# Negative maxima copied into the score banks by ScalarE for seven of nine key tiles

**Profiler page.** How to read it: one execution, slowest core, us unless ns; L and a number is a source line. 1 busy time by engine, 2 the same in 40 slices (tenths; PEclk the granted TensorE clock), 3 DMA queues, 4 the chain that set the end, 5 groups by cost and what they waited for, 6 DMA issues and landing times. The chain is left out here.

```text
span 1559.4 us, 24540 instructions
## 1 busy us (share of the span) xinstructions
PE 1329.7 (85%) x8338; PEld 822.5 (53%) x8349; DVE 976.3 (63%) x1750; ACT 677.7 (43%) x898; POOL 709.2 (45%) x323
## 2 busy tenths in 40 slices
PE   5969999999999999999999999979997676689008
PEld 4645555555555555555555555547665454468008
DVE  5265565566656656556556556573886789466884
ACT  5224343444443443444434334335554533347653
POOL 3316667577576675676676666632001322100100
PEclk9969999999999999999999999989998988799559
DMA  5420000000000000000000000032002000000001
GB/s 201 178 57 1 16 15 0 15 15 0 15 15 0 15 15 14 1 15 15 0 15 15 0 17 1 1 107 75 1 1 94 1 1 1 1 0 0 0 0 55
DMA packets 38122, 38.49 MB, mean 25 GB/s; under 512 B 2606, under 2 KB 34714, under 8 KB 38068
## 3 DMA queue, kind: packets, MB, share of 16 engines
q1 hardware_dynamic: 38068, 37.75, 7.4%
HBM read 26.49 MB, written 11.12 MB: 24 GB/s over the span
## 5 line engine op out<-in xcount | busy, mean ns | idle before, releaser
L607 POOL TENSOR_TENSOR att_acc<-att_acc,att_probs 128x1024 f32<-128x1024 f32 (+1 forms) x224 | 531.3, 2372 | 85.9 <-ACT att_probs L655 45.7
L711 DVE TENSOR_REDUCE att_mx<-att_side 128x1 f32<-128x512 f32 x528 | 338.9, 686 | 88.0 <-PE att_side L801 86.9
L655 ACT ACTIVATE att_probs<-att_sc 128x1024 f32<-128x1024 f32 x256 | 261.8, 1025 | 227.7 <-PE att_sc L842 218.8
L850 PE MATMUL att_po<-att_probs,att_v 128*64 128x512 f32 (+1 forms) x1152 | 268.4, 601 | 0.0
L602 POOL TENSOR_TENSOR att_acc<-att_probs 128x1024 f32<-128x1024 f32 x32 | 76.6, 2392 | 244.6 <-ACT att_probs L655 244.6
L850 PEld LDWEIGHTS att_po<-att_probs,att_v 128*64 128x64 f32 (+1 forms) x1152 | 74.2, 136 | 143.1 <-issue 133.3
L737 DVE SCALAR_TENSOR_TENSOR res_x<-att_side,att_o_inv,res_x 128x256 f32<-128x256 f32 x264 | 115.6, 479 | 35.5 <-PE att_side L830 25.2
L842 PE MATMUL att_sc<-att_qh,att_kh 64*128 64x512 f32 (+1 forms) x576 | 126.6, 434 | 7.3 <-ACT att_probs L655 2.8
L801 PE MATMUL att_side<-att_kh,att_qh 64*128 64x512 f32 x528 | 123.1, 462 | 6.6 <-DVE att_mx L711 5.4
L842 PE MATMUL att_sc<-att_qh,att_kl 64*128 64x512 f32 (+1 forms) x576 | 115.9, 397 | 0.0
L842 PE MATMUL att_sc<-att_qm,att_onesr 64*128 64x512 f32 (+1 forms) x576 | 115.2, 393 | 0.0
(11 more groups left out here) (313 smaller groups left out, 2427.9 us busy)
## 6 DMA issues: line engine op xcount, KB each, us to landing
v_scratch<-val_vs SPq DMA_DIRECT2D x16, 512.0 KB
att_v<-v_scratch SPq DMA_DIRECT2D x16, 512.0 KB
moe_raw<-w_upT SPq DMA_DIRECT2D x2, 1408.0 KB
res_x<-x SPq DMA_DIRECT2D x4, 512.0 KB, 6.8
moe_raw<-w_downT SPq DMA_DIRECT2D x2, 1024.0 KB, 6.5
out<-res_x SPq DMA_DIRECT2D x4, 512.0 KB, 2.9
att_qm<-att_maxrow SPq DMA_DIRECT2D x66, 2.0 KB
wv_raw<-L_xattn_Wkv SPq DMA_DIRECT2D x1, 1024.0 KB
```

Source lines behind the costliest of these rows:

```text
L607: nc.gpsimd.tensor_tensor(a[0:rows, :, :], a[0:rows, :, :], slot[0:rows, :, :], ALU.add).then_inc(acc_done, 1)
L655: nc.scalar.activation(dst, src, ACT.Exp).then_inc(exp_done, 1)
L711: nc.vector.tensor_reduce(mx[:, 4 * head + tile, half:half + 1], bank[:, :], AX.X, ALU.max).then_inc(side_done, 1)
L850: last = pe.matmul(po[rows_of[h], :], v[j // 2][0:rows, t, rows_of[h]], pr[0:rows, h, :], start=(t == 0), stop=(t == NKT - 1), skip_group_ ...
```

**Timings so far.**

| | before |
|---|---|
| time, median of 3 runs | 1567.43 us (1566.54 to 1572.8) |
| profiled execution, its own time | 1561.22 us |
| its span in the profile | 1559.4 us |
| TensorE matmul (PE) busy | 1329.7 us (85%) |
| VectorE (DVE) busy | 976.3 us (63%) |
| ScalarE (ACT) busy | 677.7 us (43%) |
| GpSimd (POOL) busy | 709.2 us (45%) |

**Reference program.**

```python
q = ln_lat @ Wq
kv = jnp.concatenate([xn, ln_lat], axis=1) @ Wkv
k, v = jnp.split(kv, 2, axis=-1)
...
weight = jnp.einsum('bhld,bhnd->bhln', q * scale, k * scale)
weight = jnp.where(full_mask[:, None, None, :], weight, neg)
weight = jax.nn.softmax(weight.astype(jnp.float32), axis=-1).astype(q.dtype)
out = jnp.einsum('bhln,bhnd->bhld', weight, v)
...
x = x + _L0_xattn_ref(ctx_1024, _layernorm(x, axis=-1), mask_BxS2_bk0, ...)
x = x + _L0_ffn_ref(_layernorm(x, axis=-1), ...)
x = x + _L1_xattn_ref(_layernorm(x, axis=-1), ctx_1024, ctx_1024, ...)
x = x + _L1_ffn_ref(_layernorm(x, axis=-1), ...)
```

**Change tried.** ScalarE copies the negative maxima into a score bank ahead of the products for key tiles 2 to 8; TensorE then adds three products on top instead of four, without starting the sum anew. Tiles 0 and 1 keep the fourth product. The maxima lie in a new tile `mlaid` (128 x 2 x 512), which two more DMAs per unit fill from the row in `qm`: each reads one partition and writes it to all 128. The copy for tile t + 2 stands right behind the exponential of tile t on ScalarE. The order of jobs changes too: a unit's scores come in groups of 4, 3 and 2 where they came in 5, 3 and 1, the maxima in groups of 8, 6 and 2 where they came in 10 and 6, and the turn comes behind two output jobs and the third key job.

```diff
+LAID = 2
...
-    first = [s[0], *m[0:2], s[1], *m[2:4], s[2], *m[4:6], *k[0], s[3], *m[6:8], s[4], *m[8:10], ("sum", 0), *v[0:4]]
-    second = [("inv", 0), s[5], *m[10:12], s[6], *m[12:14], *k[1], s[7], *m[14:16], *v[4:7]]
-    third = [("cmax", 0), ("cmax", 1), s[8], ("turn", 0), *out[0:2], *k[2], ("q", (j + 2) % UNITS), *out[2:4], *v[7:9]]
+    first = [s[0], *m[0:2], s[1], *m[2:4], s[2], *m[4:6], *k[0], s[3], *m[6:8], ("sum", 0), *v[0:3]]
+    second = [("inv", 0), s[4], *m[8:10], s[5], *m[10:12], *k[1], s[6], *m[12:14], *v[3:6]]
+    third = [s[7], *m[14:16], ("cmax", 0), ("cmax", 1), s[8], *out[0:2], *k[2], ("turn", 0), ("q", (j + 2) % UNITS),
+             *out[2:4], *v[6:9]]
...
+                sp.wait_ge(row_in, units * 32)
+                for h in range(2):
+                    sp.dma_start(mlaid[:, h, :], f32(qm[slot][h * DH:h * DH + 1, :]).unsqueeze(1).to_broadcast([1, P, TB])
+                                 ).then_inc(mlaid_in, 16)
...
+                        if LAID <= t + 2 < NKT:
+
+                            if t + 2 == LAID:
+                                act.wait_ge(mlaid_in, u * 32 + 32)
+                            act.wait_ge(exp_done, g + 1 + 2)
+                            nc.scalar.activation(sc[(j * NKT + t) % 2][:, :, :], mlaid[:, :, :], ACT.Copy).then_inc(laid, 1)
...
-                terms = ((k_h, keys, q_h), (k_h, keys, q_l), (k_l, keys, q_h), (onesr, slice(0, rows), q_m))
+                terms = [(k_h, keys, q_h), (k_h, keys, q_l), (k_l, keys, q_h)]
+                if t < LAID:
+                    terms.append((onesr, slice(0, rows), q_m))
...
-                                         start=(m == 0), stop=(m == 3))
+                                         start=(m == 0 and t < LAID), stop=(m == len(terms) - 1),
+                                         skip_group_check=(t >= LAID))
...
-                        pe.wait_ge(exp_done, g + 1)
+                        if t < LAID:
+                            pe.wait_ge(exp_done, g + 1)
+                        else:
+                            pe.wait_ge(laid, u * (NKT - LAID) + (t - LAID + 1))
```

More of the change, by code:

```diff
@@ L500, in attention_phase @@
         onesr = al.sb("onesr", [P, P], F32R)
+        mlaid = al.sb("mlaid", [P, 2, TB])
         mx = al.sb("mx", [P, 8, 3])
@@ L526, in attention_phase @@
         row_in = al.sem("row_in")
+        mlaid_in = al.sem("mlaid_in")
+        laid = al.sem("laid")
         sc_ready = al.sem("sc_ready")
@@ L547, in load_values, with row_of_maxima @@
                 sp.dma_start(v[b][0:C, NKT - 1, :], v_dram[NT + b, 0:C, ds(pair * P, P)]).then_inc(v_in[b], 16)
-            def row_of_maxima(n, slot):
+            def row_of_maxima(n, slot, units, last):
                 sp.wait_ge(side_done, n + 1)
@@ L554, in row_of_maxima @@
                                  f32(maxrow[4 * h:4 * h + 4, :])).then_inc(row_in, 16)
+                if last:
+                    return
+                sp.wait_ge(row_in, units * 32)
+                for h in range(2):
+                    sp.dma_start(mlaid[:, h, :], f32(qm[slot][h * DH:h * DH + 1, :]).unsqueeze(1).to_broadcast([1, P, TB])
+                                 ).then_inc(mlaid_in, 16)
             load_values(0, 0)
@@ L559, in _ @@
             sp.wait_ge(qm_zero, 2)
-            row_of_maxima(PRO - 2, 0)
+            row_of_maxima(PRO - 2, 0, 1, False)
             def pair(p, last):
@@ L566, in pair @@
                         if kind == "turn":
-                            row_of_maxima(p * JOBS + (PRO + n), (j + 1) % 2)
+                            row_of_maxima(p * JOBS + (PRO + n), (j + 1) % 2, p * UNITS + (j + 2),
+                                          last and j == UNITS - 1)
                         n += 1
@@ L614, in _ @@
             act.sem_inc(o_copied, 1)
+            LAYERS = NKT - LAID
             act.wait_ge(par_in, 16 * 4)
```

**Forecast.** The prediction took TensorE to bound the attention. About 1.7 us lost net in each of 32 units, added to 1567 us, gave about 1620 us, with a range of 1535 to 1960 us.

**Effect.** New time over old: 1.358, so slower.

The changed kernel took 2125.56 us (median of 4 runs, 2121.38 to 2130.06) against 1566.99 us before: 1.358 times as long, 95% interval 1.3543 to 1.3617, or 559 us more. The page of the profiled execution (2130.06 us, span 2128.3 us) shows where to look: its engines, its 40 slices, one of its groups of instructions, and the new DMA's issues.

The account below looks back on a forecast made before the run.

Parts of the forecast that it names:

- The broadcast lands as other 512 KB transfers do: Per-unit broadcast DMA: 512 KB lands in 2.9 to 6.8 us behind the row, reaching ScalarE 0 to 3 us late.
- The tail: New DMAs: 256 packets of 2 KB read two partitions; served serially, up to 25 us, time could pass 1950 us.
- Dropping the fourth product frees 1.61 us per unit: TensorE in the attention: seven fewer products per unit, each 0.23 us, free 1.61 us, 51.5 us in all.
- waits of TensorE for ScalarE's copies take back 2 to 3 us: Score groups of four and three: buffers freed only after exponential and copy, waits about 1.1 us each, 2 to 3 per unit.
- The order of jobs costs nothing by itself: Unit's job order: no term for it; only VectorE emptying two output jobs before the turn was mentioned, in the DMA chain.
- Strongest case against: Existing waits and key jobs absorb ScalarE's delays, broadcast lands early, the full 51.5 us show: 1516 us; faster was given 0.18.

**Why the prediction was wrong.**

It forecast slower, at 1620 us, between 1535 and 1960; the kernel took 2125.56 us. The direction held, the size did not.

- *The broadcast lands as other 512 KB transfers do, and reaches ScalarE 0 to 3 us late.* This is the step that failed, and it is the main cause of the outcome. The prices came from transfers that spread over 128 partitions (2.9 to 6.8 us). Each of the two DMAs here reads a single partition 128 times; the later one landed 18.3 to 18.6 us after its issue, and ScalarE waited 462.8 us in all, 14.5 us per unit. With the same bytes read from 128 partitions, and the order of jobs and the copies left as they were, they landed after 2.4 us, and the kernel took 1639.22 us: the source alone costs 481 of the 559 us. With half the bytes from one partition the later landing was 9.2 us at most and the time, in a single run, 1819.0 us.
- *The tail: reads served one after another take up to 25 us, and the time could pass 1950 us.* As far as the runs show, this mechanism was the right one, but it stood as the tail instead of as the likeliest case, and the range ended at 1960 us, which leaves 12.3 us per unit; two units took 90.76 us instead of 56.96, 16.9 us more for each. The 25 us, worked out from the queue's rows, would have been too much: measured were up to 18.6 for 512 KB, or 28 GB/s, which is what the trace gives while the reads run (27 to 28 GB/s). The Trainium skill (SBUF — State Buffer, section on Door 1, the DMA port swizzle) gives about 27 GB/s for partitions that share one port, so that two reads of 256 KB, each through one port and one behind the other, would take some 19 us, an estimate from that page; the trace agrees, with 18.3 to 18.6. The page's transfer was of four partitions and it does not speak of one partition read many times.
- *Dropping the fourth product frees 1.61 us per unit, and waits of TensorE for ScalarE's copies take back 2 to 3 us.* The net loss that follows from it, 0.4 to 1.4 us per unit, fits, but by luck, since both terms were too large. With the source of 128 partitions TensorE waited 51.2 us for copies, 1.6 us per unit, and against the new order alone its busy time in the attention fell by 23.8 us, 0.74 us per unit, though 448 matmuls were gone. Behind each wait the first matmuls start 0.34 us apart instead of 0.23, and the mean granted clock of the attention was 0.98 instead of 0.99; how much of the missing gain each of the two takes was not measured apart. Laying the maxima then cost 30.9 us net, 0.97 us per unit, so that the exchange loses on its own account, with the slow DMA out of the way.
- *The order of jobs costs nothing by itself.* The prediction gave it no term, beyond VectorE emptying two output jobs ahead of the turn. With the new order alone the kernel took 1608.33 us against 1561.3: 47.0 us, and by the trace TensorE now waits 0.78 us in a unit for the last maxima to be read and 0.64 us for the outputs to be read, 46.2 us in all.
- *Strongest case against: 1516 us.* It needed ScalarE's delays to be absorbed and the broadcast to be early; even with the early broadcast of the 128 partitions the kernel took 1639.22 us.

**What to carry to other kernels.**

Price a DMA by the partitions that it reads as well as by its bytes: 512 KB from 128 partitions and 512 KB from one row each of two partitions landed after 2.4 us against 18.6 us, and a chain from the end of one unit to the start of the next pays the difference in every unit. A saving on the bound engine that lengthens how long its output buffer is held is worth only what the buffer's turn leaves of it. Where jobs share few banks, moving a job to right behind the one whose bank it needs costs a wait per round, though no work is added.

**What the runs showed of the hardware.**

Two DMAs queued behind each other, from partitions 0 and 64, did not run side by side: issued 0.6 us apart, the first landed after 11.1 to 11.2 us and the second after 18.3 to 18.6. These are windows of the changed kernel's trace: from and to, length, busy time of TensorE, its weight loads, VectorE, ScalarE and GpSimd, TensorE's granted clock, DMA share, GB/s. The first transfer lands near 628.2, the second near 636.1.

```profile
621.00:624.00 3.00, 1.46 (x12) 0.75 (x8) 2.56 (x4) 1.02 (x1) 0.00 (x0) 1.00 0.90 27
624.00:627.00 3.00, 0.00 (x0) 0.00 (x0) 0.00 (x0) 0.00 (x0) 0.00 (x0) 1.00 0.87 27
627.00:630.00 3.00, 0.00 (x0) 0.00 (x0) 0.00 (x0) 0.00 (x0) 0.00 (x0) 0.55 0.83 42
630.00:633.00 3.00, 0.00 (x0) 0.00 (x0) 0.00 (x0) 0.00 (x0) 0.00 (x0) 0.50 0.85 28
633.00:636.00 3.00, 0.00 (x0) 0.00 (x0) 0.00 (x0) 0.00 (x0) 0.00 (x0) 0.50 0.39 21
```

The rate is 27 to 28 GB/s within each transfer, rises to 42 only where the one gives way to the other, and falls to 21 as the second runs out. Whether two partitions read at the same time would be faster was not tested.

The DMA engines show as busy, at 0.85 to 0.90, while they move 27 to 28 GB/s; with the source of 128 partitions a stretch of 6 us with one such pair moved 88 GB/s at a share of 0.24. A high DMA share is not a high rate. The queue's lines of the changed kernel and of the one whose broadcast reads 128 partitions (packets, MB, share of 16 engines' span) say the same of the whole run:

```profile
q1 hardware_dynamic: 47284, 54.53, 26.6%
```

```profile
q1 hardware_dynamic: 47284, 54.53, 9.7%
```

The same packets and bytes took 9058 us of engine time instead of 2542, which is 0.8 us more for each of the broadcast's 8192 packets, if the whole difference fell on them. That fits packets that wait for each other at the partition that they read; what limits these reads was not taken further apart than bytes against packets.

The idle engine pays once more. TensorE did nothing from 622.5 to 637.2 us, its granted clock fell to 0.5 (1.2 GHz of 2.4) near 627, and the first matmuls after such a wait start 0.43 us apart (681.53 to 681.96) where 0.23 us is usual. Eight to ten such steps per unit, 0.2 us each, are 51 to 64 us for 32 units, an estimate; measured in the attention were 50.6 us more busy time of TensorE for the same 5086 matmuls than with the source of 128 partitions (902.33 against 851.77), at a mean granted clock of 0.81 against 0.98. So of the 486.8 us that the single source adds in the attention, about a tenth is matmuls that run slower behind the waits, and the rest is idle time.
